# A four-expert mixture: the second product turned round and split in two parts, its combine weights spread over the partitions by a selecting matmul

### What is the reference?

```python
L, E, H, F, K = (4, 4, 128, 512, 2)
def _moe_layer(x, rw, rb, g, b, w1, b1, w2, b2):
    logits = jnp.einsum('bsh,he->bse', x, rw) + rb
    probs = jax.nn.softmax(logits, axis=-1)
    vals, idx = jax.lax.top_k(probs, K)
    vals = vals / vals.sum(axis=-1, keepdims=True)
    mu = x.mean(axis=-1, keepdims=True)
    xc = x - mu
    xhat = xc * jax.lax.rsqrt((xc * xc).mean(axis=-1, keepdims=True) + EPS)
    xe = xhat[None] * g[:, None, None, :] + b[:, None, None, :]
    h = jax.nn.gelu(jnp.einsum('ebsh,ehf->ebsf', xe, w1) + b1[:, None, None, :], approximate=False)
    y = jnp.einsum('ebsf,efh->ebsh', h, w2) + b2[:, None, None, :]
    expert_out = x[None] + y
    comb = jnp.einsum('bsk,bske->bse', vals, jax.nn.one_hot(idx, E, dtype=x.dtype))
    return jnp.einsum('bse,ebsh->bsh', comb, expert_out)
```

### What was edited?

- First product: the norm's scale `g` is multiplied into `w1` once per layer (DVE), its offset `b` goes through `w1` into a bias (PE, once per layer). The input is then one pair of tiles (`x_hi`, `x_lo`) for all four experts.
- Second product: the output has features on the partitions and 512 tokens as columns. `w2` and `h` are split in fp32r parts: 12 matmuls of 512 columns per expert. The high part of `h` is a Copy on ACT for each of the 16 tiles, the low part a subtraction, 10 of 16 on DVE and 6 on POOL. `w2` is split on POOL once per layer.
- Combine weights: computed by Tanh instead of Exp; split in two parts, transposed, and for every expert spread over 128 partitions by one matmul with a 0/1 matrix (`select`) into a ring of one bank, from which ACT copies them to `cwb`. DVE forms `(y + b2) * cwb` in one instruction per expert, POOL adds the four, PE transposes the sum, and DVE adds it to `xm` one step later.

The core of the diff (added lines, for PE, ACT, POOL and DVE in this order; the old body of `layer2_mixture`, shown above, is replaced by them):

```diff
--- before.py
+++ after.py
...
+        xc, xh, xT = sb("xc", [P, T, D]), sb("xh", [P, T, D]), sb("xT", [P, N])
+        x_hi, x_lo = pair("x_hi", [P, N], F32R), pair("x_lo", [P, N], F32R)
+        h = sb("h", [P, F, N])
+        h_hi, h_lo = pair("h_hi", [P, F, N], F32R), pair("h_lo", [P, F, N], F32R)
+        v, acc = sb("v", [P, E, N]), pair("acc", [P, N])
+        w1, w2 = sb("w1", [P, E, F * P]), sb("w2", [P, E, F * D])
+        w1_hi, w1_lo = sb("w1_hi", [P, E, F * P], F32R), sb("w1_lo", [P, E, F * P], F32R)
+        w2_hi, w2_lo = sb("w2_hi", [P, E, F * D], F32R), sb("w2_lo", [P, E, F * D], F32R)
+        logits, masked, rank, half, sigma, cw = (sb(n, [P, T, E]) for n in ("logits", "masked", "rank", "half", "sigma", "cw"))
+        cw_parts, cwT = sb("cw_parts", [P, T, 2 * E], F32R), pair("cwT", [2 * E, N], F32R)
...
+        turn_bank, weight_ring = bank[0], Ring(sem, "weight", bank[1:2], E)
+        hidden_ring, y_ring = Ring(sem, "hidden", bank[2:6], E * F), Ring(sem, "y", bank[6:8], E)
...
+            def body(kind, s, layer, b, par):
                 def hidden(e):
+                    pe.wait_ge(w1_split, layer * E + (e + 1))
                     for f in range(F):
+                        bank, turn_ = hidden_ring.job(s, par, e * F + f)
                         chunk = slice(f * P, (f + 1) * P)
+                        pe.wait_ge(hidden_ring.free, turn_)
+                        pe.matmul(bank[:, :], w1_hi[:, e, chunk], x_hi[par][:, :], start=True, stop=False)
+                        pe.matmul(bank[:, :], w1_hi[:, e, chunk], x_lo[par][:, :], start=False, stop=False)
+                        pe.matmul(bank[:, :], w1_lo[:, e, chunk], x_hi[par][:, :], start=False, stop=True)\
+                          .then_inc(hidden_ring.full, 1)
                 def project(e):
+                    bank, turn_ = weight_ring.job(s, par, e)
+                    pe.wait_ge(weight_ring.free, turn_)
+                    pe.matmul(bank[:, :], select[:, e, :], cwT[par][:, :], start=True, stop=True).then_inc(weight_ring.full, 1)
+                    bank, turn_ = y_ring.job(s, par, e)
+                    pe.wait_ge(y_ring.free, turn_)
+                    pe.wait_ge(w2_split, layer * E + (e + 1))
+                    for f in range(F):
+                        chunk = slice(f * D, (f + 1) * D)
+                        pe.wait_ge(h_high, s * (E * F) + (e * F + f + 1))
+                        pe.matmul(bank[:, :], w2_hi[:, e, chunk], h_hi[e % 2][:, f, :], start=(f == 0), stop=False)
+                        pe.matmul(bank[:, :], w2_lo[:, e, chunk], h_hi[e % 2][:, f, :], start=False, stop=False)
+                    for f in range(F):
+                        pe.wait_ge(*low_done(s, e, f))
+                        last = pe.matmul(bank[:, :], w2_hi[:, e, f * D:(f + 1) * D], h_lo[e % 2][:, f, :],
+                                         start=False, stop=(f == F - 1))
+                    last.then_inc(y_ring.full, 1)
+                def job(name):
+                    return turn_of(kind, s, layer, name)
+                more = kind != "last"
+                next_layer = layer + 1 if kind == "split" else layer
                 hidden(0)
+                if more:
+                    turn_x(s + 1, job("x"))
                 hidden(1)
+                turn_out(s, 1 - par, job("out"))
                 project(0)
+                if more:
+                    route(next_layer, job("logits"))
                 hidden(2)
+                if more:
+                    turn_xh(s + 1, job("xh"))
                 project(1)
+                if kind == "sum":
+                    sum_biases(layer + 1, job("bias"))
                 hidden(3)
+                if more:
+                    turn_weights(s + 1, job("cw"))
                 project(2)
                 project(3)
...
+            def copy_x(turn_):
+                act.wait_ge(turn_full, turn_)
+                act.activation(xT[:, :], turn_bank[:, :], ACT.Copy).then_inc(turn_free, 1)
+            def high_x(par, turn_):
+                act.wait_ge(turn_full, turn_)
+                act.activation(x_hi[par][:, :], turn_bank[:, :], ACT.Copy).then_inc(x_high, 1)
...
+            def tanh(n, layer):
+                act.wait_ge(bias_kept, layer + 1)
+                act.wait_ge(centred, n + 1)
+                act.activation(sigma[:, :, :], logits[:, :, :], ACT.Tanh).then_inc(sigma_ready, 1)
...
+            def spread(s, par, e):
+                bank, turn_ = weight_ring.job(s, par, e)
+                act.wait_ge(weight_ring.full, turn_)
+                act.wait_ge(y_ring.free, y_ring.drained(s, e - 2))
+                act.activation(cwb[e % 2][:, :], bank[:, :], ACT.Copy).then_inc(weight_ring.free, 1)
             def ahead():
...
+                def high(e, f):
+                    act.wait_ge(hidden_ring.free, hidden_ring.drained(s, e * F + f))
+                    act.activation(h_hi[e % 2][:, f, :], h[:, f, :], ACT.Copy).then_inc(h_high, 1)
                 def gelu(e):
+                    act.wait_ge(y_ring.free, y_ring.drained(s, e - 2))
                     for f in range(F):
+                        bank, turn_ = hidden_ring.job(s, par, e * F + f)
+                        act.wait_ge(hidden_ring.full, turn_)
+                        act.wait_ge(*(low_done(s, e - 1, f) if e else low_done(s - 1, E - 1, f)))
+                        act.activation(h[:, f, :], bank[:, :], ACT.Gelu, bias=bias[par][:, e * F + f:e * F + f + 1])\
+                           .then_inc(hidden_ring.free, 1)
+                        if f:
+                            high(e, f - 1)
+                    high(e, F - 1)
+                act.wait_ge(bias_sum, s + 1)
                 gelu(0)
+                if more:
+                    copy_x(turn_of(kind, s, layer, "x"))
                 gelu(1)
+                spread(s, par, 0)
                 gelu(2)
+                spread(s, par, 1)
+                if more:
+                    high_x(1 - par, turn_of(kind, s, layer, "xh"))
+                    tanh(s + 1, next_layer)
+                    keep_bias(1 - par, next_layer)
                 gelu(3)
+                if more:
+                    copy_weights(1 - par, turn_of(kind, s, layer, "cw"))
+                spread(s, par, 2)
+                spread(s, par, 3)
+            run(act, ahead, body, lambda: None)
...
+            def low(s, e, f):
+                pool.wait_ge(h_high, s * (E * F) + (e * F + f + 1))
+                pool.tensor_tensor(h_lo[e % 2][:, f, :], h[:, f, :], h_hi[e % 2][:, f, :].bitcast(F32), ALU.subtract)\
+                    .then_inc(low_pool, 1)
...
+            def body(kind, s, layer, b, par):
+                more = kind != "last"
+                if more:
+                    ln.gpsimd_rstd(pool, s + 1, k.minus_half[:, :])
+                    pool.wait_ge(turn_full, turn_of(kind, s, layer, "x"))
+                low(s, 0, 1)
+                if more:
+                    copy_x((b + 2) % NB)
+                low(s, 1, 1)
+                low(s, 1, 2)
+                low(s, 2, 1)
+                if kind == "split":
+                    pool.wait_ge(w2_in, 16 * (layer + 2))
+                pool.wait_ge(y_ring.free, y_ring.drained(s, 1))
+                pool.tensor_tensor(acc[par][:, :], v[:, 0, :], v[:, 1, :], ALU.add).then_inc(acc_step, 1)
+                low(s, 3, 1)
+                low(s, 3, 2)
+                if kind == "split":
+                    split_w2(layer + 1, 0)
+                pool.wait_ge(y_ring.free, y_ring.drained(s, 2))
+                pool.wait_ge(acc_step, 2 * s + 1)
+                pool.tensor_tensor(acc[par][:, :], acc[par][:, :], v[:, 2, :], ALU.add).then_inc(acc_step, 1)
+                if kind == "split":
+                    split_w2(layer + 1, 1)
+                    split_w2(layer + 1, 2)
+                pool.wait_ge(y_ring.free, y_ring.drained(s, 3))
+                pool.wait_ge(acc_step, 2 * s + 2)
+                pool.tensor_tensor(acc[par][:, :], acc[par][:, :], v[:, 3, :], ALU.add).then_inc(acc_ready, 1)
+                if kind == "split":
...
+            def weigh(n):
+                dve.wait_ge(sigma_ready, n + 1)
+                dve.scalar_tensor_tensor(cw[:, :, :], sigma[:, :, :], 1.0, half[:, :, :], ALU.add, ALU.mult)\
+                   .then_inc(cw_parted, 1)
+                dve.wait_ge(cw_parted, 2 * n + 1)
+                dve.tensor_copy(cw_parts[:, :, 0:E], cw[:, :, :]).then_inc(cw_parted, 1)
+                dve.wait_ge(cw_parted, 2 * n + 2)
+                dve.tensor_tensor(cw_parts[:, :, E:2 * E], cw[:, :, :], cw_parts[:, :, 0:E].bitcast(F32), ALU.subtract)\
                    .then_inc(cw_ready, 1)
...
+            def low_x(n, par, turn_):
+                dve.wait_ge(turn_full, turn_)
+                dve.wait_ge(x_high, n + 1)
+                dve.tensor_tensor(x_lo[par][:, :], turn_bank[:, :], x_hi[par][:, :].bitcast(F32), ALU.subtract)\
+                   .then_inc(turn_free, 1)
```

(161 more changed lines are left out.)

265 lines of the change are left out of this document (98 added, 167 removed).

### Where does the old version spend its time?

How to read it: one execution, slowest core, us unless ns; L and a number is a source line. 1 busy time by engine, 2 the same in 40 slices (tenths; PEclk the granted TensorE clock), 3 DMA queues, 4 the chain that set the end, 5 groups by cost and what they waited for, 6 DMA issues and landing times. The chain is left out here.

```text
span 2544.9 us, 45412 instructions
## 1 busy us (share of the span) xinstructions
PE 2255.7 (89%) x13784; PEld 1596.9 (63%) x13784; DVE 1770.9 (70%) x4779; ACT 1386.0 (54%) x2519; POOL 441.3 (17%) x470
## 2 busy tenths in 40 slices
PE   5888787878998998899999999999998488888878
PEld 3444455543333333699989989899997355556647
DVE  4887888877888886656565655655556677777756
ACT  2444322225777777466555555655555366666654
POOL 1222134430000000110011000110000333333331
PEclk9999889888999999899999999999999699999989
DMA  3000000000000000200000010000000000000001
GB/s 84 0 0 0 1 0 0 0 0 1 1 1 0 1 0 1 67 0 0 16 18 0 0 34 1 0 0 1 0 0 0 17 18 18 22 17 22 21 5 33
DMA packets 22458, 25.58 MB, mean 10 GB/s; under 512 B 4017, under 2 KB 12862, under 8 KB 22334
## 3 DMA queue, kind: packets, MB, share of 16 engines
q1 hardware_dynamic: 18282, 20.78, 3.0%
q10 hardware_dynamic: 4052, 3.39, 0.5%
HBM read 13.67 MB, written 2.10 MB: 6 GB/s over the span
## 5 line engine op out<-in xcount | busy, mean ns | idle before, releaser
L1443 ACT ACTIVATE a_probs<-a_bank 128x512 f32<-128x512 f32 (+3 forms) x1024 | 480.2, 520 | 175.3 <-PE a_bank L1258 84.2
L1837 PE MATMUL moe_bank<-moe_w,moe_hT 128*128 128x128 f32 x4096 | 475.5, 276 | 0.0
L1837 PEld LDWEIGHTS moe_bank<-moe_w,moe_hT 128*128 128x128 f32 x4096 | 467.3, 192 | 2.5
L1889 ACT ACTIVATE moe_hT<-moe_bank,moe_b 128x512 f32<-128x512 f32 x512 | 349.6, 689 | 218.9 <-PE moe_bank L1828 215.4
L1640 DVE TENSOR_REDUCE a_maxima<-a_best_scores 128x2 f32<-128x1024 f32 x256 | 303.5, 1221 | 68.9 <-PE a_best_scores L1237 68.8
L1636 DVE CUSTOM_DVE_ANT_0 a_best_scores<-a_best_scores,a_after_q 128x512 f32<-128x512 f32 (+3 forms) x512 | 239.9, 518 | 122.8 <-PE a_best_scores L1234 114.3
L2013 DVE SCALAR_TENSOR_TENSOR all_xm<-moe_bank,moe_cw,all_xm 128x128 f32 x512 | 143.9, 344 | 208.4 <-PE moe_bank L1837 208.3
L128 POOL TENSOR_TENSOR all_ln_rstd<-all_ln_var,all_minus_half 128x4 f32<-128x4 f32 x75 | 77.3, 1031 | 1029.7 <-DVE all_ln_var L117 1028.4
L1272 PE MATMUL a_bank<-a_probs,a_vaug 128*32 128x512 f32 (+3 forms) x2048 | 239.5, 541 | 9.6 <-ACT a_oT L1405 5.7
L1826 PE MATMUL moe_bank<-moe_xe_hi,moe_w_hi 128*128 128x512 f32 x512 | 211.4, 413 | 5.2 <-DVE moe_xe_lo L1984 3.0
L1827 PE MATMUL moe_bank<-moe_xe_lo,moe_w_hi 128*128 128x512 f32 x512 | 201.2, 393 | 0.0
(11 more groups left out here) (306 smaller groups left out, 3935.6 us busy)
## 6 DMA issues: line engine op xcount, KB each, us to landing
a_k_one<-a_k_st SPq DMA_DIRECT2D x128, 64.0 KB, 2.0
moe_w<-L_ffn_w SPq DMA_DIRECT2D x4, 1024.0 KB, 5.2
out<-all_x SPq DMA_DIRECT2D x8, 256.0 KB, 2.3
load_raw<-L_ffn_We SPq DMA_DIRECT2D x1, 512.0 KB
all_w<-L_ffn_w ACTq DMA_DIRECT2D x2, 256.0 KB
all_w_hidden<-L_attn_W_hidden ACTq DMA_DIRECT2D x1, 256.0 KB
load_raw<-L_attn_qkv_w SPq DMA_DIRECT2D x1, 192.0 KB
load_raw<-L_attn_W_qkv SPq DMA_DIRECT2D x1, 192.0 KB
```

Source lines behind the costliest of these rows:

```text
L1443: act.activation(probs[kt][:, h, weights(kt, rows(kt))], bank[:, rows(kt)], ACT.Exp, scale=SCALE)\
L1837: last = pe.matmul(bank[:, t * P:(t + 1) * P], hT[e % 2][:, f, t * P:(t + 1) * P], w2[wpar][:, e, f, :], start=(f == 0), stop=(f == F - 1))
L1889: act.activation(hT[e % 2][:, f, :], bank[:, :], ACT.Gelu, bias=b1[par][:, e * F + f:e * F + f + 1]).then_inc(to_act.free, 1)
```

### How long did it take before?

| | us |
|---|---|
| kernel before, median of 3 (lowest to highest) | 2555.78 (2547.31 to 2556.04) |
| the profiled execution's own time | 2546.65 |
| span of the profile | 2544.9 |
| PE busy over the span | 2255.7 (89%) |
| DVE busy | 1770.9 (70%) |
| ACT busy | 1386.0 (54%) |
| POOL busy | 441.3 (17%) |

### What did the forecast say?

ACT's work in a loop with PE was taken to bound the step: 28.7 us plus waits of 1.6 and 1.8, about 32.1. The 3.3 extra times 32 is 106, plus some 8, giving 2668 us, range 2605 to 2740.

### Faster or slower?

The kernel now needs 6.4% more time.

The changed kernel took 2715.11 us (median of 4 runs, 2708.07 to 2722.87) against 2552.75 us before (2547.31 to 2556.04): a ratio of 1.0639, 95% interval 1.0601 to 1.0677. It is 162 us slower. The profiled execution's span is 2710.5 us, 165.6 more than before.

A forecast was written before the change was run, and what follows sets the result against it.

The forecast's parts named there:

- PE alone would gain: PE's work in a mixture step falls to about 26.3 us, 2.5 less; by PE alone the kernel is 80 us faster.
- A second product with its selecting matmul: On PE, per expert: twelve matmuls at 2.87 us plus a selecting one at 0.24, together 3.1 us, against 3.82 before.
- ACT's work and the tail behind it set the step: In each step, ACT's 24.6 us, then project 3 and the next hidden product's start (4.1), make 28.7 us.
- The wait before the Gelus of expert 2: ACT waits 1.6 us for weight 0, which DVE does after low(1,3) and add_out.
- The wait before the Gelus of expert 3: ACT waits 1.8 us for weight 1, behind Tanh, low_x and the weighing chain.
- The sum of a step: A mixture step takes about 32.1 us, 3.3 more than before, from ACT's work, the tail and two waits.
- The granted clock: PE's 28.80 us in a step before were taken at full clock; no term for a lower clock was added.
- Layer ends: The layer ends and the last addition add some 8 us to the kernel.
- Tanh might reload its table: On ACT, Tanh may need its table reloaded beside Gelu's, lengthening a step further; no size given.
- The rival by which the kernel would come out at 2480 us: Both DVE waits and part of the copies overlap, PE stays the limit: near 2480 us; chance of faster 0.13.

### Why was the prediction right, and where it was not?

The prediction said slower, 2668 us in a range of 2605 to 2740; measured were 2715. Direction and range hold. The main cause of the slowdown is this: PE, which had next to no gaps before, now waits for other engines in every step, 102.7 us in 30 steps against 2.3, and its granted clock falls to 0.93 on average from 1.00, which stretches the rest. That the waits come from the order of instructions is shown. With DVE's addition of the last step's output moved ahead of one unrelated subtraction, the kernel took 2646.2 us instead of 2715.1; with the weighting of expert 1 moved ahead of the next step's input and router weights as well, nothing else changed, 2591.0, and the clock of plain steps was 1.00 again. What that leaves is 41 us over the kernel before, 35 of them in the 30 steps, and these lie at the layer ends: with both moves the plain steps are 0.4 us shorter on average than before, and the nine steps around the three layer ends together 46.6 us longer.

Point by point:

- **PE alone would gain.** Forecast were 26.3 us of PE work a step instead of 28.8; it was 27.67, and 26.96 with both moves, where PE stands still less often. The direction was right, the term too small by 0.7 to 1.4 us. A second product with its selecting matmul was forecast at 3.1 us; from the selecting matmul to the product behind it 3.25 us pass. The first split matmul starts 0.43 us after the selecting one, which was priced at 0.24.

```profile
1509.50 0.50 PE L1876 MATMUL moe_bank<-moe_cwT,moe_select 8*128 8x512 f32 x1
1509.93 0.50 PE L1883 MATMUL moe_bank<-moe_h_hi,moe_w_hi 128*128 128x512 f32 x1
...
1512.75 0.39 PE L1868 MATMUL moe_bank<-moe_x_hi,moe_w_hi 128*128 128x512 f32 x1
```

- **ACT's work and the tail behind it set the step: 24.6 + 4.1 us.** The forecast was that ACT's line of work up to its third copy of spread weights, and behind it the second product of expert 3 and the start of the next first product, would alone take 28.7 us. This step failed. Up to that copy ACT was busy for 21.1 us, not 24.6 (21.7 in the whole step); the tail took 4.3 (1520.27 to 1524.58). That is 25.4 us, less than PE's own 27.0 to 27.7, so by this sum PE would set the step if the two waits below were gone, as it nearly does with both moves (busy for 26.96 of 27.97 us). Durations were added where starts should have been: a Gelu and a copy in turn start 1.09 us apart as a pair (Gelu at 1508.97, the next at 1510.06), though their durations are 0.68 and 0.63.
- **The wait before the Gelus of expert 2 (1.6 us).** It is 3.74 us. The forecast had ACT waiting for DVE's weighting of expert 0. That path is real: with the addition moved alone, ACT waits 1.83 us for it. In the changed kernel a longer one hides it, which the forecast did not have: PE stood 2.49 us before the router's matmul, for the bank that DVE's addition frees, and so came late with the first product of expert 2. The forecast went through DVE's order but did not ask which of PE's jobs had lost its own bank.
- **The wait before the Gelus of expert 3 (1.8 us).** Measured 1.87, by the path named.
- **The sum of a step, 32.1 us.** At full clock it was 31.05. That these are near is partly luck: ACT's term was too large by 3.5 us, the first wait too small by 2.1, the tail by 0.2.
- **The granted clock.** It is not in the sum; the forecast took 1.00 from the kernel before. Of the 21 plain steps four ran at 1.00 (31.1 us, one with a table load 32.2), the others at 0.90 to 0.95. On average they took 32.67, 1.6 more than 31.05. An estimate from these rows: six of them hold a table load worth some 1.2 us, which is 0.3 on average, and the other 1.3 is the clock. In the version with both moves PE's two gaps in a plain step are 0.56 and 0.45 us, and the clock stays at 1.00.
- **Layer ends.** Forecast were 8 us for them and the last addition. This term was mis-sized: the nine intervals around the three layer ends took 68 us more than before, of which 21 to 36 is what plain steps lost too (2.35 us at full clock, 3.95 on average, nine times). With one of 16 bias products left at each, the kernel took 2691.2 us. The rest was not taken apart by a run: splits of weights on DVE and POOL beside the load of the next weights, where PE waits up to 3.88 us before the router's matmul.
- **Tanh might reload its table.** It does not. Before, Exp had 32 loads of 1.28 us; after, no load stands before Tanh, and nine stand before Gelu, at the turns of loops. The Trainium skill, "ScalarE: Activation LUTs", section "Table sets: the hidden batching unit", says that functions are loaded as named sets, and counts one load for two functions of one set; by that rule the trace has Tanh and Gelu in one set, and the nine at the loop turns are more than it asks for. The loads saved could bring nothing here, since PE had no gap in a step before. But the nine that are left now cost time: with both moves a plain step takes 29.14 us with such a load and 27.97 without, both at full clock, while before the change steps with more loads took the same 28.72 us as the others.

The rival by which the kernel would come out at 2480 us, the waits overlapping and PE staying the limit, was tried in its best case: with the copies of the high parts left out (Gelu writes the split tile itself, the low parts are zero) a plain step took 27.65 us, and the kernel still 2557.0, in a single run. PE's gain of about 1 us a step, not 2.5, and the layer ends are why.

What stays open: how much of a layer end is due to the splits of the weights, and how much of the clock's fall each gap causes.

### What carries over to other kernels?

When a change makes several jobs share one buffer, list for each job on the bottleneck engine who frees the buffer, and what stands ahead of that instruction in its own engine's fixed order; here one subtraction ahead of it left PE idle for 2.5 us in a step, moving it saved 69 us, and two moved lines together 124. Cost an engine by the distance of starts, not by the sum of durations. A saving of 1 us of matrix work in 29 is lost at once if PE gets gaps: with the two moves 67.6 us of gaps went in 30 steps, and with them 46.0 us of PE's busy time for the same products, as the granted clock rose from 0.93 to 0.97.

### What did the runs show of the hardware?

- PE's clock can fall although PE is busy. In the version without high copies PE was busy for 27.72 of 28.00 us at a granted clock of 1.00, then for 3.40 of 3.40 us with the 32 instructions of one-column products; in the 4.00 us from there on the clock is 0.50, with PE busy all the time. In the changed kernel it is 0.68 over the 4.80 us behind the products, and with one product instead of 16 it is 1.00. That 0.50 is the lower of the two levels, 1.2 GHz; the Trainium skill, "TensorE: Matmul & The Clock Gate", Part 1, states the same two levels, and the windows of 0.50 and 1.00 agree.
- A DVE subtraction with both inputs in SBUF, 0.69 us alone, takes 1.50 us when a POOL subtraction of the same kind is under way, and ends 0.54 us after POOL's last (two on POOL from 1501.46 to 1503.99, DVE from 1503.03 to 1504.53). The Trainium skill, "SBUF — State Buffer", section "Who interferes with whom", states that a DVE instruction with two SBUF inputs contends with a GpSimd instruction that reads SBUF, at a shared port pair that it calls an exclusive lock; these times agree with that but for 0.15 us, as the DVE instruction alone takes 0.69 and not 0.54. With one of the two POOL subtractions moved to DVE, ahead of this one, both took 1.39 us together, and the kernel 2690.1 instead of 2715.1 us.
- An ACTIVATE that follows another on ACT starts 0.1 us or so before the earlier one's recorded end, between different functions and tiles too: Gelu at 1508.97 for 0.68 us, the copy behind it at 1509.54.
